# Group loops by tile count on VectorE and ScalarE, and a group's finish placed among the next group's output transposes

## The diff under test

VectorE and ScalarE get one loop per tile count, as TensorE has, with a last group of each count written apart on VectorE. A group's `finish` leaves its place after the preparation: its products stand between the output transposes of the next group, now in bank 4, and `project_out` (bank 4 too) stands behind the next group's `turn_maxima`. `turn_out` on TensorE therefore exists once for each tile count that the last group can have, chosen by a register. The third ring slot no longer waits for `x_added` but for `t_free`. The last group is finished after the loops. (`max_begun`, a new semaphore that VectorE raises in `max_end`, is waited for by nothing; `n_a` counts groups begun.)

```diff
...
@@ -812,7 +814,7 @@
                 before = pe.snap(n_s)
                 before_c = pe.snap(n_c)
                 before_m = pe.snap(n_m)
-                groups = pe.snap(n_g)
+                begun = pe.snap(n_a)
                 held = [None, None, None]
                 def slot_free(slot, scores, i):
@@ -824,7 +826,7 @@
                         else:
                             pe.wait_ge(m_free, before_m + (was + 1))
                     elif slot == 2:
-                        pe.wait_ge(x_added, groups + 1)
+                        pe.wait_ge(t_free, pe.snap(n_t) + 2)
                     held[slot] = (scores, i)
                 def scores(x):
@@ -842,7 +844,8 @@
                 def av(m):
                     cp, kt = m // tk, m % tk
                     if m == 0:
-                        pe.wait_ge(v4_full, groups + 1)
+                        pe.wait_ge(v4_full, begun + 1)
+                        wait_count(pe, x_added, n_g, 1)
                     if kt == 0:
                         pe.wait_ge(o_free, before_c + (cp + 1))
                     pe.wait_ge(s_free, before + (last_pair(m, banks) + 1))
@@ -869,16 +872,38 @@
                     m += 1
                 if held[2] is not None and not held[2][0]:
                     pe.wait_ge(m_free, before_m + (held[2][1] + 1))
+                pe.reg_add(n_a, n_a, 1)
                 pe.reg_add(n_s, n_s, n_pairs)
                 pe.reg_add(n_c, n_c, 4)
                 pe.reg_add(n_m, n_m, m_pairs)
-            def turn_out(tq):
+            def finish(q, tq, expert):
+                if expert:
+                    t = nc.tensor.matmul(bank[4][:, :], ON[:, q, :], GT[:, q, :], start=(q == 0), stop=(q == tq - 1))
+                else:
+                    t = nc.tensor.transpose(bank[4][:, q * P:(q + 1) * P], ON[:, q, :], ident[:, :])
+                if q == tq - 1:
+                    t.then_inc(u_full, 1)
+            def finish_ready(tq, expert):
+                pe.wait_ge(o_free, pe.snap(n_c) + 1)
+                pe.wait_ge(t_free, pe.snap(n_t) + 2)
+                wait_count(pe, x_added, n_g, 1)
+                if expert:
+                    pe.reg_add(n_e, n_e, tq)
+                    wait_count(pe, gt_built, n_e)
+            def turn_out(tq, last_tq, expert):
+                if last_tq:
+                    finish_ready(last_tq, expert)
+                    finish(0, last_tq, expert)
                 pe.wait_ge(o_free, pe.snap(n_c) + 2)
-                wait_count(pe, u_kept, n_g, 1)
-                wait_count(pe, x_added, n_g, 1)
                 for q in range(tq):
+                    if 0 < q < last_tq:
+                        finish(q, last_tq, expert)
                     pe.reg_add(n_t, n_t, 1)
                     wait_count(pe, t_free, n_t)
                     for c in range(4):
@@ -927,28 +952,14 @@
                 wait_count(pe, xt_kept, n_x)
                 nc.tensor.matmul(bank[1][:, :], Wqk[:, 0, :], xT, start=True, stop=True).then_inc(q_full, 1)
-            def finish(g, tq, expert):
-                if expert:
-                    pe.wait_ge(t_free, pe.snap(n_t) + 2)
-                    pe.reg_add(n_e, n_e, tq)
-                    wait_count(pe, gt_built, n_e)
-                    for q in range(tq):
-                        t = nc.tensor.matmul(bank[6][:, :], ON[:, q, :], GT[:, q, :], start=(q == 0), stop=(q == tq - 1))
-                else:
-                    pe.wait_ge(t_free, pe.snap(n_t) + 2)
-                    for q in range(tq):
-                        t = nc.tensor.transpose(bank[6][:, q * P:(q + 1) * P], ON[:, q, :], ident[:, :])
-                t.then_inc(u_full, 1)
             def project_out(e, expert):
                 pe.reg_add(n_g, n_g, 1)
                 wait_count(pe, u_kept, n_g, 1)
                 for i in range(TB):
                     w = Wo[:, bass.ds(e, 1), :].rearrange("p e d -> p (e d)") if expert else cWo[:, :]
-                    t = nc.tensor.matmul(bank[7][:, i * D:(i + 1) * D], Usb[:, i * P:(i + 1) * P], w, start=True, stop=expert)
+                    t = nc.tensor.matmul(bank[4][:, i * D:(i + 1) * D], Usb[:, i * P:(i + 1) * P], w, start=True, stop=expert)
                     if not expert:
-                        t = nc.tensor.matmul(bank[7][:, i * D:(i + 1) * D], ones[0:1, :], cBo[:, :], start=False, stop=True)
+                        t = nc.tensor.matmul(bank[4][:, i * D:(i + 1) * D], ones[0:1, :], cBo[:, :], start=False, stop=True)
                 t.then_inc(y_full, 1)
             context_prepare()
@@ -970,18 +981,31 @@
                 pe.wait_ge(nm_loaded, pe.snap(n_b) * 16 + 16)
                 pe.reg_add(n_b, n_b, 1)
                 attend(b, TB, 2, None if last else (b + 1, TB, K, 2))
-                turn_out(TB)
-                if not last:
+                if last:
+                    turn_out(TB, TB, False)
+                    project_out(0, False)
+                else:
+                    with pe.If(b > 0):
+                        turn_out(TB, TB, False)
+                    with pe.Else():
+                        turn_out(TB, 0, False)
                     wait_count(pe, m_free, n_m)
                     turn_maxima()
+                    with pe.If(b > 0):
+                        project_out(0, False)
                     with pe.If(b < B - 3):
                         context_prepare()
-                finish(b, TB, False)
-                project_out(b, False)
+            def finish_all(tq, expert):
+                finish_ready(tq, expert)
+                for q in range(tq):
+                    finish(q, tq, expert)
             with pe.Fori(0, B - 1, 1) as b:
                 context(b, False)
             context(B - 1, True)
+            finish_all(TB, False)
+            project_out(0, False)
             pe.wait_ge(x_added, 1 + B)
@@ -1096,6 +1120,12 @@
             prepare_sized(first[2], counts[2])
             g = counter(pe, "g")
+            t_last = counter(pe, "t_last")
+            e_last = counter(pe, "e_last")
+            def project_last():
+                project_out(pe.snap(e_last, min_val=0, max_val=E - 1), True)
             def group(v, last):
@@ -1112,13 +1142,17 @@
                     for w in [*range(v + 1, TB + 1), 0]:
                         with pe.If(tnext == w):
                             attend(this, v, v, (this + 1, w, w * P, max_shape(w)[0]) if w else None)
-                turn_out(v)
+                for w in range(v + 1):
+                    with pe.If(pe.snap(t_last) == w):
+                        turn_out(v, w, True)
                 wait_count(pe, m_free, n_m)
                 turn_maxima()
+                with pe.If(this > 0):
+                    project_last()
                 with pe.If(this < NG - 3):
                     prepare_sized(group_at((this + 3) % NG), tiles((this + 3) % NG), v)
-                finish(this, v, True)
-                project_out(pe.snap(group_at(this) % E), True)
+                pe.reg_mov(t_last, v)
+                pe.reg_mov(e_last, pe.snap(group_at(this) % E))
                 pe.reg_add(g, g, 1)
             for v in range(1, TB + 1):
@@ -1130,6 +1164,10 @@
                 with pe.If(many > 0):
                     group(v, True)
                 pe.nop()
+            for w in range(1, TB + 1):
+                with pe.If(pe.snap(t_last) == w):
+                    finish_all(w, True)
+            project_last()
             wait_count(pe, nms_full, n_nm)
         @block.scalar
@@ -1300,7 +1338,7 @@
             def keep_tokens():
                 act.reg_add(a_u, a_u, 1)
                 wait_count(act, u_full, a_u, 1)
-                nc.scalar.copy(Usb, bank[6][:, :]).then_inc(u_kept, 1)
+                nc.scalar.copy(Usb, bank[4][:, :]).then_inc(u_kept, 1)
             for b in range(2):
                 context_prepare(b == 0)
@@ -1308,11 +1346,13 @@
             context_prepare()
             with act.Fori(0, B, 1) as b:
                 attend(TB, 2)
+                with act.If(b > 0):
+                    keep_tokens()
                 with act.If(b < B - 1):
                     keep_maxima()
                 with act.If(b < B - 3):
                     context_prepare()
-                keep_tokens()
+            keep_tokens()
             act.wait_ge(ln_var, 4)
@@ -1354,15 +1394,25 @@
                 expert_prepare(g)
             keep_maxima()
             expert_prepare(2)
-            with act.Fori(0, NG, 1) as g:
-                tc = act.value_load(cnti[0:1, bass.ds(g, 1)], min_val=0, max_val=TB)
-                for v in range(1, TB + 1):
-                    with act.If(tc == v):
-                        attend(v, v)
+            a_g = counter(act, "a_g")
+            def group(v):
+                attend(v, v)
+                this = act.snap(a_g, min_val=0, max_val=NG - 1)
+                with act.If(this > 0):
+                    keep_tokens()
                 keep_maxima()
-                with act.If(g < NG - 3):
```

(79 more changed lines are left out.)

## What the kernel has to compute

```python
def _L1_xattn_ref(x, context, w_q, ..., w_o, b_o):
    ...
    scores = jnp.einsum('bqhd,bkhd->bhqk', q, k) * scale
    weights = jax.nn.softmax(scores, axis=-1)
    out = jnp.einsum('bhqk,bkhd->bqhd', weights, v).reshape(B, Lq, D)
    return out @ w_o + b_o

def _L1_ffn_ref(x, router_w, router_b, wq, ..., wo, bo):
    ...
    _, top2 = jax.lax.top_k(probs, 2)
    for e in range(e_total):
        member = (top2 == e).any(-1)
        ...
        att = jnp.einsum('bqhd,bkhd->bhqk', q, k) * sm_scale
        att = jnp.where(validg[:, None, None, :], att, -1000000000.0)
        att = jax.nn.softmax(att, axis=-1)
        y = jnp.einsum('bhqk,bkhd->bqhd', att, v).reshape(b, s, d)
        y = y @ wo[e] + bo[e]
        out = out.at[bidx, order].add(wg[..., None] * y)
    return out
```

## Where the time went without the edit

| | |
|---|---|
| median of 3 runs (lowest, highest) | 1259.02 us (1257.5, 1264.71) |
| the profiled execution: its time, its span | 1260.55 us, 1258.8 us |
| mean granted TensorE clock | 0.783 of full speed |
| TensorE matmuls busy | 829.6 us (66%) |
| VectorE / ScalarE / GpSimd busy | 619.7 / 458.9 / 186.4 us |
| chain that ended last | TensorE 44%, issue 17%, ScalarE 13%, VectorE 13%, DMA 4% |
| queries filled by DMA (QS), transfers of 128 / 96 / 64 KB | 48 / 12 / 30 |

### One profiled run, no edit

How to read it: one execution, slowest core, us unless ns; L and a number is a source line. 1 busy time by engine, 2 the same in 40 slices (tenths; PEclk the granted TensorE clock), 3 DMA queues, 4 the chain that set the end, 5 groups by cost and what they waited for, 6 DMA issues and landing times.

```text
span 1258.8 us, 18651 instructions
## 1 busy us (share of the span) xinstructions
PE 829.6 (66%) x4566; PEld 394.5 (31%) x4567; DVE 619.7 (49%) x1133; ACT 458.9 (36%) x626; POOL 186.4 (15%) x223
## 2 busy tenths in 40 slices
PE   4675306258888744467647787677777877869775
PEld 2453105023333234345324443233323232222312
DVE  6227883154334074633425564646584754737501
ACT  1213831115444621222213343234342633626373
POOL 7000001000100010123213233030304003020100
PEclk9656757559789855556768998779898988979898
DMA  2000000343300001111313223323312204000001
GB/s 72 1 0 1 0 0 7 33 40 30 35 2 24 3 1 25 37 26 27 44 23 38 29 34 43 35 30 31 38 20 30 29 7 47 4 3 0 2 1 36
DMA packets 49578, 27.95 MB, mean 22 GB/s; under 512 B 16758, under 2 KB 49311, under 8 KB 49439
## 3 DMA queue, kind: packets, MB, share of 16 engines
q1 hardware_dynamic: 47989, 26.04, 16.4%
q10 hardware_dynamic: 1449, 0.40, 0.1%
HBM read 5.30 MB, written 1.05 MB: 5 GB/s over the span
## 4 chain that ended last, share of the span: by engine, by line
PE 44%; issue 17%; ACT 13%; DVE 13%; DMA 4%; DVEq 4%; SPq 3%; POOLq 1%; POOL 0%; ACTq 0%
PE bank L851 11%; ACT arena L1289 9%; PE bank L837 8%; PE bank L788 6%; DMA KS<-arena 4%; PE bank L1047 3%; DVE arena L1568 2%; PE bank L937 2%; PE bank L756 2%; PE bank L949 2%; SPq L399 2%; PE bank L885 2%; SPq L400 2%; DVE arena L1378 1%; PE bank L722 1%
## 5 line engine op out<-in xcount | busy, mean ns | idle before, releaser
L1568 DVE TENSOR_REDUCE arena<-bank 128x2 f32<-128x1024 f32 (+4 forms) x290 | 309.1, 1084 | 176.7 <-PE bank L788 130.0
L1289 ACT ACTIVATE arena<-bank 128x1024 f32<-128x1024 f32 (+1 forms) x290 | 280.9, 990 | 250.5 <-PE bank L837 235.3
L788 PE MATMUL bank<-KS,QS 125*128 (+2 forms) x848 | 183.1, 324 | 68.2 <-ACT arena L1289 34.0
L837 PE MATMUL bank<-QS,KS 128*128 (+1 forms) x720 | 185.6, 359 | 52.7 <-DVE arena L1568 34.0
L851 PE MATMUL bank<-arena 128*9 128x512 f32 (+3 forms) x1440 | 161.4, 528 | 29.9 <-ACT arena L1289 24.4
L788 PEld LDWEIGHTS bank<-KS,QS 125*128 (+1 forms) x848 | 83.9, 105 | 166.0 <-issue 126.5
L837 PEld LDWEIGHTS bank<-QS,KS 128*128 (+1 forms) x720 | 60.4, 101 | 202.3 <-issue 173.8
L885 PE MATMUL bank<-ident,arena 128*128 128x128 f32 x212 | 36.9, 321 | 50.7 <-issue 27.7
L570 POOL COPY arena<-arena 128x576 f32 (+1 forms) x20 | 13.8, 690 | 374.7 <-PE bank L851 365.5
L538 POOL TENSOR_TENSOR arena<-arena 128x256 f32<-128x256 f32 (+1 forms) x27 | 24.6, 913 | 284.3 <-ACT arena L1255 284.3
L1047 PE MATMUL bank<-arena 128*128 128x128 bf16 (+3 forms) x192 | 44.5, 392 | 32.5 <-issue 32.5
(11 more groups left out here) (250 smaller groups left out, 975.5 us busy)
## 6 DMA issues: line engine op xcount, KB each, us to landing
QS<-arena SPq DMA_DIRECT2D x48, 128.0 KB
KS<-arena SPq DMA_DIRECT2D x24, 128.0 KB
QS<-arena SPq DMA_DIRECT2D x30, 64.0 KB
KS<-arena SPq DMA_DIRECT2D x30, 64.0 KB
QS<-arena SPq DMA_DIRECT2D x12, 96.0 KB
KS<-arena SPq DMA_DIRECT2D x12, 96.0 KB
Wraw<-in_L_ffn_wq_dram SPq DMA_DIRECT2D x17, 64.0 KB, 1.8
Wraw<-in_L_ffn_wk_dram SPq DMA_DIRECT2D x17, 64.0 KB, 1.9
```

The lines of the kernel that those rows point to most:

```text
L788: t = nc.tensor.matmul(ring[max_slot(j)][:, b, jj * (512 // mh):jj * (512 // mh) + n], QS[0:MAXR, bass.ds(at + (h * HS + qt * P), P)], KS[ ...
L837: t = nc.tensor.matmul(ring[score_slot(x)][:, b, jj * N:(jj + 1) * N], KS[:, bass.ds(at + (h * HS + kt * P), P)], QS[:, bass.ds(at + h * H ...
L1289: nc.scalar.activation(to, ring[score_slot(x)][:, :, 0:hp * N], ACT.Exp).then_inc(s_free, 1)
L1568: nc.vector.tensor_reduce(mrun[:, at:at + 2 * mh].rearrange("p (b j) -> p b j", b=2), ring[max_slot(j)][:, :, :].rearrange("p b (j k) -> p ...
```

## Forecast, written ahead of the run

Waits between engines between attentions were taken as the limit. Gains of 42 us (large groups), 35 (small) and 6 (context), less 16 for TensorE's choice and 3 for the last finish, left about 64: 1195 us, 8 in 10 within 1168 to 1235.

## Measured

The edit saved 4.4% of the run time.

The changed kernel takes 1204.92 us (median of 4 runs, 1198.2 to 1212.62) against 1260.12 us before: ratio 0.956, 95% interval 0.9496 to 0.9625, so faster by about 55 us.

What follows compares the result with a forecast made beforehand.

Steps and rivals of the forecast that it cites:

- the main mechanism: Between two attentions of the expert stage the engines mostly wait for each other; the change acts on that gap.
- the jumps: VectorE's jump to the right tile count's code, removed: about 4 us per large group, 2 us per small one.
- the finish: Moved under TensorE's wait for VectorE, nearly free: 3 us per large group with its copy, 1.5 us per small one.
- the return to the loop's head: VectorE going back to the head of its loop between groups: 2.72 us, claimed to stay after the change.
- TensorE's choice among the bodies of turn_out: After each attention TensorE picks a body and jumps across code: a cost of 1 us a group, 16 us.
- the strongest way to the other side: TensorE's jumps cost 4.00 us in 16 groups, three tile-count changes 14.8 us each: 108 against 83 us, 1284 us; slower 0.06.
- Transfers as the hidden limit: Follow-up theory: query and key transfers hid gain in two-tile groups; thinned, about 1187 us, distance between kernels over 60 us.

## Review

### Why the prediction was right, and which of its terms were not

The prediction was 1195 us within 1168 to 1235; 1204.92 us was measured, 55 us less than before, where 64 were forecast. The direction and the main mechanism held. The sum held because two of its errors, the jumps too small and the finish too large, were of opposite sign: that part of the hit is luck.

**VectorE's jumps: the cause, and undersized.** The prediction said that VectorE, picking the code of a tile count inside one loop over all groups, came late to the first row maximum, and that a loop per tile count takes away the jump (4 us in each of 6 large groups, 2 us in each of 10 small ones, 44 us) but keeps the 2.72 us of the return to the loop's head. The main cause of the measured gain is this: VectorE waited for its own code. With the loop changed on VectorE alone the kernel took 1198.15 us, 0.9477 of the time before; with those of both engines and nothing else, 1202.45 us. Between the last instruction of a group of four tiles and the first maximum of the next VectorE then stood idle 0.20 us instead of 7.05 us, so the return to the head costs nothing visible once the loop holds a single tile count. That step of the prediction failed. VectorE's idle time for issue at the first maximum and at the start of `max_end` was 41.7 and 24.0 us before, 65.7 together, and 1.8 us after; the second of these was in no term.

Between groups the loops alone took 33 us off the way to the first maximum. Inside the attentions they took 21 us more, which no term held. 10.6 us of these lie in the first three of the 14, of one tile each, where VectorE's waits at the start of `max_end` (3.49, 4.08 and 6.76 us) are gone. 9.0 us lie in the five largest. There TensorE, which had run ahead, stood still for VectorE's first maximum. In the kernel before, in one of them, it worked no product from 1044.9 to 1046.9 us, and from 1046.9 to 1057 us the granted clock was 0.50 (1.2 GHz) instead of 1.00: two score products took 1.03 us and not 0.59. That attention took 55.15 us, at a mean clock of 0.94. With the loops alone the clock was 1.00 all through it and it took 53.01 us. The difference lies ahead of the fourth maximum, as in all five; behind it the two run alike (48.2 and 48.6 us to the end). How much of it is the clock and how much TensorE's late resumption, 1.37 us behind the start of the first maximum, no run separates.

The instruction queue shows what VectorE waited for. Each packet has its time in the trace of the kernel before: q14, one of the two queues that load instructions, moved one packet of 8192 bytes at 1043.58 us and one at 1046.58 us, one in each of the two waits of 2.72 and 4.00 us. Of the 15 waits for issue that make up the 65.7 us, 13 hold at least one such packet. On the whole q14 loaded 0.78 MB in 96 packets before, 0.22 MB in 27 after, and 0.21 MB in 26 with VectorE's loop alone, and it stayed at 96 packets where VectorE kept its old loop. The Trainium skill says, in "Runtime: NRT & Kernel Launch", Instruction fetch mechanics, that an engine holds only two blocks of instructions, loaded in sequence, and that a taken branch to a target outside them must wait for a load; the packets inside the waits of 2.72 and 4.00 us agree with that, and so does the 0.20 us of a loop with one tile count, though no run here counts the blocks.

**The finish's new place: the term that was oversized.** The prediction gave 3 us in each of 6 large groups and 1.5 us in each of 10 small ones, 33 us, and 6 us in the context stage, because TensorE would reach the next group sooner. Moved alone, with VectorE's and ScalarE's old loops, the finish gave 1255.67 us, ratio 0.9938, 5 to 8 us. On top of the loops it gave nothing that can be measured: 1202.45 us without it, 1204.92 us with it, the runs of both spread over 10 us and more. TensorE did reach its first score sooner than with the loops alone, by 22 us over 15 gaps of the expert stage and by 10 us over three gaps of the context stage (8 us against the kernel before). But in the expert stage the finish had been running beside VectorE's preparation of a later group, one-hot matrices of 3.10 us among it, so VectorE's first maximum moved by only 12.5 us. In three of the four gaps between groups of two tiles it moved by 1.2 us at most, where 1.5 us each were forecast for the finish; in the fourth by 3.0 us.

Part of this was paid back. The stretch from the last copy of outputs to the end grew from 19.4 to 27.3 us, where 3 us were forecast: the last finish has nothing to stand behind, the one before it lengthens the last turning of outputs, and GpSimd begins the last one-hot matrices only when the moved finish has freed their buffer, so that TensorE waits 4.88 us for them. With these matrices left out the stretch was 24.2 us, so they are 3 of the 8. Within the attentions, from the first maximum to the next `max_end`, the 14 groups took 7 us longer after than with the loops alone (346.7 against 339.6 us, from the same timelines). 5.8 us of these lie in the five largest, again ahead of the fourth maximum: where VectorE's first maximum stood 3.3 us behind the first score the attention took 54.68 us at a mean clock of 0.97, where it stood 1.1 us behind it took 53.02 us at 1.00, as with the loops alone. Both attentions are of the changed kernel:

```profile
924.83:979.51 54.68, 46.89 (x243) 12.39 (x248) 39.70 (x36) 31.48 (x34) 1.91 (x3) 0.97 0.30 30
996.58:1049.60 53.02, 46.17 (x247) 12.50 (x250) 39.71 (x35) 33.08 (x36) 3.66 (x6) 1.00 0.30 30
```

So, by these attentions, a part of TensorE's head start, which the moved finish gives it, is lost again as a wait for VectorE at the start of the attention.

**TensorE's choice among the bodies of turn_out: no cost in a steady group.** 1 us a group, 16 us in all, was forecast. In groups of four tiles the first instruction of that section starts 2.14 us after the last attention product of the group started (1048.08 to 1050.22 us), where it was 2.02 us before (1103.90 to 1105.92 us). Over the 13 groups without a change of tile count it lies between 0.3 us earlier and 0.2 us later, and in the last one 0.5 us later. The three long stalls at a change of tile count stayed: 27.7 us before, 24.0 after, so the strongest way to the other side, TensorE paying what VectorE had paid, didn't come. The same section of the Trainium skill gives TensorE a larger store of instructions than most other engines; the steady groups agree with that, though no run here measures the store.

**Transfers as the hidden limit: no.** With an eighth of the bytes in the transfers of queries and keys the kernel before took 1247.96 us and the changed one 1196.94 us, 12.8 and 8.0 us less than with whole transfers. They stayed 51.0 us apart, so the transfers had hidden none of the gain.

In sums: the forecast was 44 us for the jumps, 39 for the finish, less 19. Measured were 58 to 63 us for the jumps, and for the finish with all its costs between nothing, on top of the loops, and 5 to 8 us, alone.

### What to carry to other kernels

Where an engine in a loop branches among bodies of different size, look for "issue" as the releaser of its first instruction behind the branch: if it is microseconds, and another engine waits for that instruction, give each case its own loop, on the engine that comes last before all. Before moving work off the gap of one engine, see what the others do in the same gap: work that overlaps another engine's tail is already free, and moving it only exposes the tail. Look at the work behind the gap as well, and at its granted clock: here a shorter stall of TensorE went with a next attention 2 us shorter. Work deferred by one iteration is paid at the end of the loop without cover, together with every engine that was queued behind it.

### What the runs showed of the hardware that was not expected

- The way back to the head of a loop on VectorE between two groups of four tiles cost 2.72 us in the loop with the bodies of all tile counts and at most 0.20 us in the loop with one.
- ScalarE's loop, which had the same form with four bodies of `attend`, could stay as it was: 1198.15 us with it, 1202.45 us without it.
- The transfer of a group's maxima, one of 48 partitions, takes 3.87 and 3.89 us in the chain of waits of the changed kernel, in its last two gaps, where neither a finish nor a preparation stands behind it. TensorE was idle 4.13 us ahead of its first score in one and 4.92 us in the other. In the kernel before the finish, its copy and the projection stood there, and no wait of TensorE for this transfer is listed in the expert stage from 535 us on.
- The granted clock of TensorE was 1.00 (2.4 GHz) from 1050 to 1056 us, up to that transfer; TensorE then did almost nothing for 4 us, and from 1061 to 1064 us the granted clock was 0.50 (1.2 GHz). Two score products there take 1.01 us, and 0.59 us inside the attention, where it is 1.00 again (timeline of the changed kernel):

```profile
1061.31 1.01 PE L839 MATMUL bank<-QS,KS 128*128 x2 [4.13 <-DMA QS<-arena]
...
1068.27 0.59 PE L839 MATMUL bank<-QS,KS 128*128 x2
```
